# Cross attention: output products of two chunks in one stretch, with four buffers of exponentials

**Profile.** The page is one execution under the profiler, slowest core; times in us unless marked ns, Lnnn a source line. Parts: engine busy times, 40 slices in busy tenths (PEclk is TensorE's granted clock), DMA queues, the critical chain, the costliest instruction groups (busy, mean ns, idle before and its releaser), DMA issues. The chain is left out here.

```text
span 3128.0 us, 100463 instructions
## 1 busy us (share of the span) xinstructions
PE 2937.5 (94%) x35392; PEld 2057.5 (66%) x35392; DVE 2267.4 (72%) x3920; ACT 1718.4 (55%) x3314; POOL 1501.8 (48%) x2417
## 2 busy tenths in 40 slices
PE   7999899999979999997999889999999999998898
PEld 5777455555545565565777667777777777776455
DVE  4666599999975545554455479999998998996566
ACT  3555466666621111111455458888888888887443
POOL 3555587878740000000444445555555555554565
PEclk9999799999989999998899889999999999999999
DMA  5000288888870000004200047887888888884110
GB/s 135 1 0 1 72 211 222 217 223 218 222 220 7 14 14 14 8 7 102 56 0 0 2 110 185 190 193 186 191 191 189 191 190 190 189 192 117 39 44 31
DMA packets 207447, 358.61 MB, mean 115 GB/s; under 512 B 36508, under 2 KB 162636, under 8 KB 199644
## 3 DMA queue, kind: packets, MB, share of 16 engines
q1 hardware_dynamic: 206028, 355.90, 47.5%
q10 hardware_dynamic: 1296, 1.12, 0.1%
HBM read 264.72 MB, written 85.07 MB: 112 GB/s over the span
## 5 line engine op out<-in xcount | busy, mean ns | idle before, releaser
L2833 DVE TENSOR_REDUCE cross_part_max<-cross_max_ps 100x2 f32<-100x960 f32 (+1 forms) x768 | 854.7, 1155 | 89.1 <-PE cross_max_ps L2738 47.7
L2650 ACT ACTIVATE cross_probs<-cross_prob_ps 124x400 f32<-124x400 f32 x1536 | 731.8, 503 | 175.5 <-PE cross_prob_ps L2750 124.2
L2750 PE MATMUL cross_prob_ps<-cross_query_op,cross_key_op 108*128 108x100 bf16 x6144 | 525.4, 209 | 7.2 <-issue 3.3
L2750 PEld LDWEIGHTS cross_prob_ps<-cross_query_op,cross_key_op 108*128 108x128 bf16 x6144 | 363.8, 97 | 206.0 <-ACT cross_probs L2650 69.5
L2734 PE MATMUL cross_max_ps<-cross_key_op,cross_query_op 96*100 96x480 bf16 (+1 forms) x1536 | 461.1, 374 | 2.2 <-DVE cross_part_max L2833 2.2
L2768 PE MATMUL cross_out_ps<-cross_probs,cross_values 120*32 120x100 f32 x12288 | 344.1, 252 | 0.0
L1072 ACT ACTIVATE moe_tanh_g<-moe_gate_ps 128x512 f32<-128x512 f32 (+1 forms) x112 | 61.8, 552 | 464.9 <-PE moe_up_ps L1125 462.0
L2768 PEld LDWEIGHTS cross_out_ps<-cross_probs,cross_values 120*32 120x32 f32 x12288 | 259.4, 110 | 30.9
L787 DVE TENSOR_REDUCE attn_row_max<-attn_score_ps 100x8 f32<-100x800 f32 x128 | 127.1, 993 | 205.4 <-PE attn_score_ps L627 202.0
L1059 POOL TENSOR_TENSOR moe_rstd<-moe_var_eps,shared_minus_half 128x4 f32<-128x4 f32 x7 | 7.1, 1010 | 536.8 <-DVE moe_var_eps L1277 536.8
L1952 POOL TENSOR_TENSOR memory_parts<-memory_rest,memory_parts 128x1464 bf16<-128x1464 f32 x63 | 227.9, 3618 | 4.9
(11 more groups left out here) (259 smaller groups left out, 6137.1 us busy)
## 6 DMA issues: line engine op xcount, KB each, us to landing
cross_key_op<-key_parts SPq DMA_DIRECT2D x384, 183.0 KB, 2.8
key_parts<-memory_parts SPq DMA_DIRECT2D x567, 122.0 KB
cross_key_op<-key_parts SPq DMA_DIRECT2D x384, 122.0 KB, 2.7
memory_keys<-in_ctx SPq DMA_DIRECT2D x32, 1320.0 KB
cross_keys<-in_ctx SPq DMA_DIRECT2D x32, 1320.0 KB
cross_key_op<-key_parts SPq DMA_DIRECT2D x384, 61.0 KB, 3.4
memory_keys<-in_ctx SPq DMA_DIRECT2D x32, 124.0 KB
cross_keys<-in_ctx SPq DMA_DIRECT2D x32, 124.0 KB
```

Source lines behind the costliest of these rows:

```text
L2650: nc.scalar.activation(probs[:, c, i, :], prob_ps[0:LAST, i % 2, 0:FOUR_Q], ACT.Exp, scale=SCALE).then_inc(probs_ready, 1)
L2750: last = nc.tensor.matmul(prob_ps[0:FULL, i % 2, n * SEQ:(n + 1) * SEQ], key_op[g][:, c, i, n * TILE:n * TILE + FULL], query_op[:, FOUR * ...
L2833: nc.vector.tensor_reduce(part_max[:, h:h + 2, c], max_ps[0:SEQ, 2 * pair:2 * pair + 2, 0:chunk_width(c)], AX.X, ALU.max).then_inc(max_tak ...
```

**Timings so far.**

| | before |
|---|---|
| median of 3 runs | 3128.25 us (3125.58 to 3128.8) |
| profiled execution, its time and its span | 3129.93 us, 3128.0 us |
| granted TensorE clock, mean | 0.972 |
| TensorE busy | 2937.5 us (94%) |
| VectorE busy | 2267.4 us (72%) |
| ScalarE busy | 1718.4 us (55%) |
| GpSimd busy | 1501.8 us (48%) |

**Task.**

```python
scores = jnp.einsum('bhqd,bhkd->bhqk', qh, kh) / math.sqrt(hd)
qi = jnp.arange(Sq)[:, None] + (Sk - Sq)
ki = jnp.arange(Sk)[None, :]
scores = jnp.where((ki <= qi)[None, None], scores, MASKED_BIAS)
attn = jax.nn.softmax(scores, axis=-1)
out = jnp.einsum('bhqk,bhkd->bhqd', attn, vh)
```

**Patch.** The number of buffers for the exponentials of a chunk goes from three to four, and the chunk's buffer is now its number in the row modulo four. TensorE no longer makes the output products of one chunk after each step: after every second step (the odd ones of the twelve) it makes those of two chunks, three and two steps back. The score matmuls, the exponentials and their order are the same.

```diff
-    SLOTS = CHUNKS
+    SLOTS = 4
...
-                    view = probs[:, CHUNKS - 1, :, HIDES_AT // TILE * SEQ:FOUR_Q]
+                    view = probs[:, (CHUNKS * g + CHUNKS - 1) % SLOTS, :, HIDES_AT // TILE * SEQ:FOUR_Q]
...
-                    nc.scalar.activation(probs[:, c, i, :], prob_ps[0:LAST, i % 2, 0:FOUR_Q], ACT.Exp,
+                    nc.scalar.activation(probs[:, (CHUNKS * g + c) % SLOTS, i, :], prob_ps[0:LAST, i % 2, 0:FOUR_Q], ACT.Exp,
...
-                                                    probs[0:rows, c, i, n * SEQ:(n + 1) * SEQ],
+                                                    probs[0:rows, (CHUNKS * g + c) % SLOTS, i, n * SEQ:(n + 1) * SEQ],
...
                 def apply_before(b, g, c):
-                    if c == CHUNKS - 1:
-                        apply(b, g, 0)
-                    elif g:
-                        apply(b, g - 1, c + 1)
-                    elif not number(b) or b >= 1:
-                        apply(b - 1, GROUPS - 1, c + 1)
+                    at = CHUNKS * g + c
+                    if at % 2:
+                        for back in (3, 2):
+                            if at >= back:
+                                apply(b, (at - back) // CHUNKS, (at - back) % CHUNKS)
+                            elif not number(b) or b >= 1:
+                                apply(b - 1, GROUPS - 1, CHUNKS + at - back)
```

**Forecast.** TensorE was taken as the bound before; after the change, waits on its consumers make a pair 5.8 us against 5.54, about 0.27 us times 192 = 52 us more. Forecast: 3180 us, range 3130 to 3215.

**Outcome.** Change in run time: +1.8%.

The changed kernel takes 3185.62 us in the median (3183.76 to 3187.89) against 3128.53 us before: a ratio of 1.0185, with a 95% interval of 1.0167 to 1.0203, or 57 us. The profiled execution took 3184.57 us, its span is 3182.8 us, at a mean granted clock of 0.973 (0.972 before).

The account below looks back on a forecast made before the run.

Parts of the forecast that it names:

- The sum: Per pair of steps, from the first score load after a stretch: 0.47 + 3.2 + 0.2 + 0.15 + 0.27 + 1.49 = 5.8 us.
- 0.27 and 52: Predicted growth of a pair of steps, about 0.27 us against 5.54, times 192 = 52 us in all.
- ScalarE's loop, 5.8 us a pair: Cross attention: first exponential, seven ScalarE instructions, last score bank, output products and stretch take 5.8 us a pair.
- The term that no row had shown, about 0.15 us of signal: Signal time, about 0.15 us, counted between the last score bank's load and the output products.
- VectorE's loop, 5.6 to 5.7 us: Cross attention: maxima start 0.8 us in, fourth pair goes at 3.1; with last banks and stretch 5.6 to 5.7 us.
- Most of it is waiting for ScalarE: Of the 52 us of growth in cross attention, most was to be new waiting of TensorE for ScalarE.
- the larger loop counts: A pair was forecast at ScalarE's 5.8 us, with VectorE's loop near it at 5.6 to 5.7 us.
- TensorE is the bound of before: Cross attention before the change: TensorE busy in all 200 us of a window, VectorE in 181, ScalarE in 165.
- The 29 us: Gain from saving 192 ends of output stretches, 0.15 us each, if TensorE alone ruled; about 3100 us then.

**Why the prediction was right, and where it was off.**

**Direction, size and range.** 3180 us was forecast, in a range of 3130 to 3215, with slower at 0.82; 3185.62 was measured. The gain was to be a saved end of an output stretch (the run of output products, after which the load engine sits idle for 0.15 us), the loss a longer loop of waits. Two steps of scores (a step is four heads with a third of the keys) are throttled by their consumers, since TensorE is only two PSUM banks of scores ahead of ScalarE and two pairs of heads ahead of VectorE; then comes a stretch in which the consumers have nothing to do. That is the main cause, and it is shown. With the order of before put back and the fourth buffer kept the kernel took 3124.6 us against 3125.0 of before, so the order alone costs. In the new order with both consumers cut (exponentials 337 in place of 503 ns, maxima 660 in place of 1155 ns) it took 3092.8 us, no more than the old order with the same cuts, 3095.3 us, so it costs only through what TensorE waits for. The changed kernel's TensorE waits 51.5 us before the score matmuls for the probabilities, 50.4 of it for exponentials; before the change it was 7.2 us.

That the number came so close is partly luck. The sum stood for a pair of steps like all others, at 5.8 us. Measured are five pairs of 5.71 us on average and one, steps 8 and 9 of each row of the batch, of 6.58, which the prediction didn't foresee: together 5.86. And the terms of its sum add to 5.78 us, which is 0.24 over 5.54 and 46 us, where it went on with 0.27 and 52.

**ScalarE's loop, 5.8 us a pair.** With VectorE out of the way, its reductions halved, the pair took 5.73 us, so the sum of first exponential, seven instructions, last bank and stretch held within 0.07 us. In one pair of the changed kernel, read record by record, the terms are 0.47 us to the first exponential, 3.43 to the end of the sixth (3.4 in the sum), 0.05 from there to the load of the last bank, 0.28 to the output products and 1.55 for the stretch and its end (1.49). The term that no row had shown, about 0.15 us of signal, was 0.05. TensorE also waits earlier, 0.23 us at the join of the two steps; but ScalarE works almost without a break from its first exponential to the last one of the pair, so it is its pace that lets the last bank go, as the sum has it.

**VectorE's loop, 5.6 to 5.7 us.** With the exponentials halved the pair took 5.75 us on average. That is 5.54 to 5.78 us, 5.63 on average, in five of the six pairs of a row, as forecast, and 6.41 in steps 8 and 9. There the forecast lacked a path: in the changed kernel ScalarE waits 0.61 us in step 8 for VectorE to end the layer normalisation of the row before, and the third set of scores of step 9 then waits 1.04 us for ScalarE.

**"Most of it is waiting for ScalarE" failed.** Against the kernel before on the same chip the changed kernel loses 57 us, 44 with short exponentials, 34 with short maxima, and it gains 32 with both short. So each loop by itself is enough to hold TensorE at 5.73 to 5.75 us, and neither is most of it. That both together make 5.86, more than either, has two reasons in the trace. First, in some pairs of a row the one loop is the longer and in some the other: in five of the six pairs the changed kernel takes the larger of the two times with one consumer short, within 0.03 us, so the prediction's rule, the larger loop counts, holds there pair by pair. Second, in steps 8 and 9 the two are linked: from the start of the stretch to the end of VectorE's maxima, to ScalarE, which waits for VectorE there, and back to TensorE. That pair grew from 5.90 to 6.58 us, 0.68 us, as much as the stretch's loads grew by (0.67 to 1.36 us), and with VectorE's maxima halved it takes 5.87. It is a third of the whole loss. The trace's waits name the exponential in nearly all cases, here too, though it is VectorE that came late.

**"TensorE is the bound of before" held only in part.** In a window of 200 us in the stage TensorE was busy all the time, and a saved end of 0.15 us, 192 times, was priced at 29 us. With both consumers cut the old order got 30 us faster, 5.41 in place of 5.54 us a pair, so some waits were hidden in those 200 us. The Trainium skill, Perfetto Trace Analysis, Identifying the Most-Contended Engine, says that matmul busy share is no good measure of how close TensorE is to its roofline. The trace agrees as far as that: 100% busy, and still 30 us to be had from its consumers.

**The 29 us were hardly to be had.** Even with fast consumers the new order gained 2.5 us, within the spread, and 4 us by the starts of the exponentials in one trace each. The old stretch stood between a step's last scores and the next step's first, which need the third exponential of the step before, and it covered that latency for nothing. With the stretch gone from every second join, the wait stands there instead: with both consumers cut, the weight loads of 400 us of the new order hold 11.2 us less of stretch ends than those of the old, and 23.2 us of waits for exponentials in their place. These idle times overlap matmuls, and in the old order the matmuls are busy in all 200 us, the ends included; so the ends are there, once per stretch in every run, but that one costs 0.15 us of time, as the 29 us took it, no run shows. The Trainium skill, TensorEngine Tiling (Array Packing), Key Properties, says that a change of tiling mode drains TensorE, and here the output products use four column strips and the scores the whole array. The 0.15 us fit that, though no run here changes the tiling, and on entering a stretch, which is such a change too, the loads sit idle for 0.08 us only (2303.36 to 2303.44).

**A threshold, not a slope.** With the work whole and 8 of the 32 output matmuls of a pair moved back to the join, so that the long stretch was three quarters as long (its loads 1.02 in place of 1.36 us), the kernel took 3136.4 us: 49 of 57 us came back. In five of the six pairs of a row the time is that of before within 0.04 us; steps 8 and 9, which had grown by 0.68 us, got back the 0.34 us that the stretch lost. So in this kernel a longer stretch cost nothing until a loop of waits passed the pair's time of before, and from there on it cost its full length.

What stays open: how much of the 30 us hidden in the kernel before belongs to ScalarE and how much to VectorE, and, since no old order was run with one cut alone, what the new order costs against such a partner. No run changed the number of score banks, so that two of them are what keeps TensorE so close to its consumers is read from the program and the waits.

**What to carry to other kernels.**

Before you merge two short stretches of an engine's work into a long one, look at what the short ones covered: here they filled the latency between a score bank and the exponential that frees it, and a merged stretch leaves one join bare and starves the consumers at the other. Sum each consumer's loop (first input, its own work up to the buffer that the producer needs, the rest of the producer's round, the stretch) and compare it with the producer's own time. Do that for each step of a round and not for the mean: here a third of the loss sat in one pair of six, where one consumer waits for the other once per round, and a chain through both is longer than the loop of either. More buffers behind the consumer didn't help: with the order of before, the fourth buffer of exponentials changed nothing (3124.6 against 3125.0 us).

**What the runs showed of the hardware.**

An exponential of 124 x 400 took 503 ns and one of 124 x 200 took 337 ns; a maximum of two heads over 960 columns took 1155 ns and over 480 columns 660 ns. Half of the columns thus took away a third and 43% of the time: if the rest grows with the columns, about 0.17 us of each is fixed (2 x 337 - 503 = 171 ns, 2 x 660 - 1155 = 165 ns). The idle time of the weight loads at the end of a stretch, 0.15 us (0.19 in one place), was the same after stretches whose loads took 0.33, 0.67, 1.02 and 1.36 us.
